# Attention turns of a fused transformer block: second normalisation, router bias, v bias and page counting rearranged

**Profiler page.** The page is one execution under the profiler, slowest core; times in us unless marked ns, Lnnn a source line. Parts: engine busy times, 40 slices in busy tenths (PEclk is TensorE's granted clock), DMA queues, the critical chain, the costliest instruction groups (busy, mean ns, idle before and its releaser), DMA issues.

```text
span 2251.1 us, 33511 instructions
## 1 busy us (share of the span) xinstructions
PE 1405.3 (62%) x10404; PEld 711.4 (32%) x10404; DVE 1232.6 (55%) x4261; ACT 750.4 (33%) x1583; POOL 1141.5 (51%) x1190
## 2 busy tenths in 40 slices
PE   3657777777777777778777864677767666600000
PEld 1223333323323323323333332455545444400000
DVE  3746776576576676676677536433333333333333
ACT  0134443343343443433444530122345444400000
POOL 1001345455455444544555567200677777777776
PEclk9678876776776776776788865788888889755555
DMA  4684444353353454444445312699999999932221
GB/s 134 205 264 127 126 130 137 121 142 118 120 167 101 127 152 128 117 135 127 120 138 157 113 50 72 208 305 291 322 340 328 328 333 330 330 99 59 58 60 54
DMA packets 291782, 381.08 MB, mean 169 GB/s; under 512 B 46466, under 2 KB 175763, under 8 KB 291476
## 3 DMA queue, kind: packets, MB, share of 16 engines
q1 hardware_dynamic: 234644, 267.71, 39.8%
q0 software_dynamic: 32768, 67.17, 9.6%
q10 hardware_dynamic: 24192, 44.05, 5.2%
HBM read 218.58 MB, written 160.18 MB: 168 GB/s over the span
## 4 chain that ended last, share of the span: by engine, by line
POOL 23%; DVE 21%; PE 21%; issue 15%; SPq 10%; DMA 8%; ACT 2%; POOLq 0%; ACTq 0%; DVEq 0%
POOL vh L1373 15%; DVE masked L538 8%; SPq L1267 6%; POOL pages L753 5%; PE bank L677 3%; DMA prob<-pages 3%; PE bank L528 2%; PE bank L849 2%; PE bank L850 2%; PE bank L614 2%; PE bank L417 2%; PE bank L406 1%; SPq L1274 1%; DMA pages<-h,pos_s 1%; DVE xn L823 1%
## 5 line engine op out<-in xcount | busy, mean ns | idle before, releaser
L1373 POOL DMA_INDIRECT vh<-results,pos_all x512 | 500.6, 978 | 316.7 <-DMA results<-v_ext 162.4
L753 POOL DMA_INDIRECT pages<-h,pos_s x512 | 499.1, 975 | 169.1 <-issue 169.1
L538 DVE CUSTOM_DVE_ANT_0 masked<-bank,cb_all 128x512 bf16<-128x512 f32 (+3 forms) x1024 | 444.3, 484 | 255.3 <-PE bank L528 254.7
L641 ACT ACTIVATE prob<-bank 128x512 f32<-128x512 f32 x640 | 347.0, 595 | 499.8 <-PE bank L626 498.0
L1383 DVE TENSOR_TENSOR vh<-vh,wts_all 128x1024 f32<-128x1024 f32 x64 | 79.2, 1238 | 398.6 <-DMA vh<-results,pos_all 398.6
L528 PE MATMUL bank<-km,qm 64*128 64x512 bf16 (+3 forms) x1024 | 193.9, 362 | 111.0 <-DVE rmax L538 75.2
L677 PE MATMUL bank<-prob,v_ext 128*32 128x512 f32 (+3 forms) x2048 | 253.5, 579 | 2.1 <-ACT prob L641 1.9
L1291 PE MATMUL bank<-c_all,prob 128*128 128x128 f32 x672 | 132.0, 328 | 158.1 <-DMA prob<-pages 157.7
L614 PE MATMUL bank<-qe,ke 64*128 64x512 bf16 (+3 forms) x1024 | 163.5, 349 | 41.9 <-ACT prob L641 31.0
L1291 PEld LDWEIGHTS bank<-c_all,prob 128*128 128x128 f32 x672 | 84.5, 162 | 201.6 <-DMA prob<-pages 191.8
L1326 PE MATMUL bank<-prob,ke 64*128 64x128 f32 x1344 | 142.0, 338 | 0.5 <-ACT ke L1318 0.5
(11 more groups left out here) (184 smaller groups left out, 1955.4 us busy)
## 6 DMA issues: line engine op xcount, KB each, us to landing
prob<-wexp SPq DMA_DIRECT2D x672, 96.0 KB
pages<-free_rows SPq DMA_DIRECT2D x42, 1024.0 KB, 8.0
prob<-pages SPq DMA_DIRECT2D x168, 256.0 KB
results<-v_ext ACTq DMA_DIRECT2D x168, 256.0 KB
qm<-q_stacks SPq DMA_DIRECT2D x64, 256.0 KB, 3.5
km<-k_stacks SPq DMA_DIRECT2D x64, 256.0 KB, 5.1
qe<-q_stacks SPq DMA_DIRECT2D x64, 256.0 KB, 3.9
ke<-k_stacks SPq DMA_DIRECT2D x64, 256.0 KB, 4.8
```

What stands on the lines that cost most here:

```text
L538: last = e.tensor_tensor_reduce(out=masked[:, g % 2, c0:c0 + (i + 1) * P], in0=MX[g % 2][:, c0:c0 + (i + 1) * P], in1=mask_w[:, S - (i + 1 ...
L641: e.activation(prob[:, slot, :], ST[g % 3][:, :], ACT.Exp, scale=SCALE).then_inc(s_exa, 1)
L753: e.indirect_dma_start(out=pages, in_=h2[:, t, :], in_offset=None, out_offset=bass.IndirectOffsetOnAxis(ap=pos_s[:, t * TOPK + k:t * TOPK ...
L1373: e.indirect_dma_start(out=y8[:, i, k, :], out_offset=None, in_=results[0:ready * 4 * GRP * P, :], in_offset=bass.IndirectOffsetOnAxis(ap= ...
```

**Starting point.**

| what | value |
|---|---|
| median of 3 executions | 2259.13 us (2256.61 to 2265.36) |
| the profiled execution's own time | 2252.93 us |
| its span | 2251.1 us |
| TensorE matmul (PE) busy | 1405.3 us, 62% |
| VectorE (DVE) busy | 1232.6 us, 55% |
| ScalarE (ACT) busy | 750.4 us, 33% |
| GpSimd (POOL) busy | 1141.5 us, 51% |
| chain that ended last | POOL 23%, DVE 21%, PE 21%, issue 15%, SP queue 10%, DMA 8%, ACT 2% |

**Reference program.**

```python
# x: (16, 512, 128); 16 heads of 8; 160 experts, top 8, inner width 64
mod = (_silu(c) @ wmod).reshape(16, 6, 1, -1)
sa, ca, ga, sb, cb, gb = (mod[:, i] for i in range(6))   # ga, gb kept at 0.25 or more in size
h = _layernorm(x) * (1 + ca) + sa
qkv = h @ qkv_w.T + qkv_b            # rope on q and k, causal softmax, out = attn @ v
x = x + ga * (out @ proj_w.T + proj_b)
h = _layernorm(x) * (1 + cb) + sb
logits = h @ router_w.T + expert_bias[None, :]
top_w, top_idx = jax.lax.top_k(_sigmoid(logits), 8)      # weights normalised, times 2.5
x = x + gb * (routed(h, top_idx, top_w) + shared(h))     # silu(h @ w_gate) @ w_down
```

**Patch.** The v bias is no longer added to v on VectorE. Since the softmax weights of a row sum to one, it is carried through the projection once, in the setup, and joins the projection's bias; v then leaves PSUM by a ScalarE copy. The router's bias row is cut into three bfloat16 parts in the setup, moved to three partitions through DRAM, and added to the logits by one bfloat16 matmul of depth 3 where a float32 one of depth 1 was. The page count takes 11 VectorE operations per sequence in place of 15; page numbers are held in rows, and two buffers alternate. In `post`, an empty step follows the measuring of the second layer norm, and the transposing of the normalised rows has a step of its own behind the step of its second half; the cut between the two parts of `post` moves from 16 to 17. `pre` is spread over 0.02 to 0.90 of the turn (it was 0.0 to 0.85), and the first part of the scatters over 0.54 to 0.99 (0.5 to 0.98).

```diff
+        eb_part = sb("eb_part", [3, NE], BF16)
...
-        rows = sb("rows", [1, 2, NE])
+        rows = sb("rows", [1, 2, 2, NE])
         filled = sb("filled", [1, NE], BF16)
         fill = sb("fill", [1, NE])
         total = sb("total", [1, NE])
-        total_i = sb("total_i", [1, NE], I32)
-        full_i = sb("full_i", [1, NE], I32)
+        newp_i = sb("newp_i", [1, NE], I32)
         newp = sb("newp", [1, NE])
-        endp = sb("endp", [1, NE])
-        cur = sb("cur", [1, NE])
+        endp = sb("endp", [1, 2, NE])
         curd = sb("curd", [1, NE])
-        nextp = sb("nextp", [1, 1])
...
+        eb_all = logit[0:1, 0:2, :].rearrange("p t k -> p (t k)").bitcast(BF16)[:, 0:3 * NE]
+        eb_cut = [eb_all[:, k * NE:(k + 1) * NE] for k in range(3)]
+        eb_left = logit[0:1, 2, :]
...
-                e.memset(nextp[:, :], float(NE)).then_inc(s_set, 1),
-                e.wait_ge(s_const, 112),
-                e.tensor_copy(cur[:, :], iota_e[0:1, :]).then_inc(s_set, 1),
+                e.memset(endp[:, 1, :], float(NE)).then_inc(s_set, 1),
+                e.wait_ge(s_const, 96),
+                e.tensor_scalar(rows[:, 0, 1, :], iota_e[0:1, :], float(P), float(P), ALU.mult, ALU.add).then_inc(s_set, 1),
...
+                              e.matmul(MA[:, 6 * NB:6 * NB + 1], col["wp"], col["bv"],
+                                       start=True, stop=True).then_inc(s_modp, 1)]},
...
+                e.tensor_scalar(bpv[:, :], MA[:, 6 * NB:6 * NB + 1], col["bp"], None, ALU.add).then_inc(s_modd, 1),
+                e.wait_ge(s_modd, 10),
+                e.tensor_scalar(ga_bp[:, :], mod[:, 2, :], bpv[:, 0:1], None, ALU.mult).then_inc(s_modd, 1),
+
+                e.tensor_copy(eb_cut[0], eb_row[:, :]).then_inc(s_eb, 1),
+                e.wait_ge(s_eb, 1),
+                e.tensor_tensor(eb_left, eb_row[:, :], eb_cut[0], ALU.subtract).then_inc(s_eb, 1),
+                e.wait_ge(s_eb, 2),
+                e.tensor_copy(eb_cut[1], eb_left).then_inc(s_eb, 1),
+                e.wait_ge(s_eb, 3),
+                e.tensor_tensor(eb_cut[2], eb_left, eb_cut[1], ALU.subtract).then_inc(s_eb, 1)]},
+            {"sp": lambda e: [
+                e.wait_ge(s_eb, 4),
+                e.dma_start(eb_d, eb_all).then_inc(s_ebd, 16),
+                e.wait_ge(s_ebd, 16),
+                e.dma_start(eb_part[:, :], eb_d[0, :].rearrange("(k e) -> k e", e=NE)).then_inc(s_ebd, 16)]},
         ]
-        MODDONE = 10
+        MODDONE = 11
...
-                pre_d.wait(e, "v", n - 1)
+                pre_p.wait(e, "T", n - 1)
...
             def v_keep(e):
                 pre_p.wait(e, "v", n)
-                pre_d.done(e.tensor_tensor(
-                    vh[:, bass.ds(n, 1), :].rearrange("p o (t d) -> p (o t) d", d=D),
-                    MA[:, :].rearrange("p (t d) -> p t d", d=D),
-                    bv_bc[:, :].rearrange("p (o d) -> p o d", o=1).broadcast_to([P, NT, D]), ALU.add), "v")
-
-            steps.insert(len(steps) - 1, {"pe": v_proj, "dve": v_keep})
+                pre_a.done(e.activation(vh[:, bass.ds(n, 1), :].rearrange("p o t -> p (o t)"), MA[:, :],
+                                        ACT.Identity), "v")
+
+            steps.insert(len(steps) - 1, {"pe": v_proj, "act": v_keep})
...
-                pre_d.wait(e, "v", n)
+                pre_a.wait(e, "v", n)
...
-            steps += [{"pe": att_turn, "dve": residual}, {"dve": measure, "pool": rs}]
+            steps += [{"pe": att_turn, "dve": residual}, {"dve": measure, "pool": rs}, {}]
...
-            steps.append({"dve": lambda e: norm(e, 1), "pe": turn, "act": modulate})
+            steps += [{"dve": lambda e: norm(e, 1)}, {"pe": turn, "act": modulate}]
 
             for half in range(2):
                 def route(e, half=half):
                     A_.wait(e, "h2T_keep" if half == 0 else "log0", n)
+                    if n == 0 and half == 0:
+                        e.wait_ge(s_ebd, 32)
                     for k in range(2):
                         t = 2 * half + k
-                        e.matmul(MB[:, k * NE:(k + 1) * NE], ones_row[:, :], eb_row[:, :], start=True, stop=False)
+                        e.matmul(MB[:, k * NE:(k + 1) * NE], onesb[0:3, :], eb_part[:, :], start=True, stop=False)
...
+            now, then = n % 2, (n + 1) % 2
             paging = (
                 ("total", lambda e: e.tensor_tensor(total[:, :], fill[:, :], MB[0:1, 0:NE], ALU.add)),
-                ("total_i", lambda e: e.tensor_scalar(total_i[:, :], total[:, :], float(P - 1), None, ALU.add)),
-                ("full_i", lambda e: e.tensor_scalar(full_i[:, :], total_i[:, :], 7, None, ALU.logical_shift_right)),
-                ("newp", lambda e: e.tensor_scalar(newp[:, :], full_i[:, :], -1.0, 0.0, ALU.add, ALU.max)),
-                ("endp", lambda e: e.tensor_tensor_scan(endp[:, :], newp[:, :], zero_row[:, :], nextp[:, :],
-                                                        ALU.add, ALU.add)),
-                ("curd0", lambda e: e.tensor_tensor(curd[:, :], endp[:, :], newp[:, :], ALU.subtract)),
-                ("jump0", lambda e: e.tensor_tensor(rows[:, 0, :], curd[:, :], cur[:, :], ALU.subtract)),
-                ("jump", lambda e: e.tensor_scalar(rows[:, 0, :], rows[:, 0, :], float(P), -float(P), ALU.mult, ALU.add)),
-                ("openrow", lambda e: e.tensor_scalar(rows[:, 1, :], cur[:, :], float(P), float(P), ALU.mult, ALU.add)),
+                ("newp_i", lambda e: e.tensor_scalar(newp_i[:, :], total[:, :], -0.5 - P / 2, 1.0 / P, ALU.add, ALU.mult)),
+                ("newp", lambda e: e.tensor_scalar(newp[:, :], newp_i[:, :], 0.0, None, ALU.max)),
+                ("endp", lambda e: e.tensor_tensor_scan(endp[:, now, :], newp[:, :], zero_row[:, :],
+                                                        endp[:, then, NE - 1:NE], ALU.add, ALU.add)),
+                ("curd0", lambda e: e.tensor_tensor(curd[:, :], endp[:, now, :], newp[:, :], ALU.subtract)),
+                ("jump", lambda e: e.scalar_tensor_tensor(out=rows[:, now, 0, :], in0=curd[:, :], scalar=float(P),
+                                                          in1=rows[:, now, 1, :], op0=ALU.mult, op1=ALU.subtract)),
                 ("filled", lambda e: e.tensor_scalar(filled[:, :], fill[:, :], -float(P), None, ALU.add)),
                 ("fill", lambda e: e.scalar_tensor_tensor(out=fill[:, :], in0=newp[:, :], scalar=-float(P),
                                                           in1=total[:, :], op0=ALU.mult, op1=ALU.add)),
-                ("curd1", lambda e: e.scalar_tensor_tensor(out=curd[:, :], in0=endp[:, :], scalar=-1.0, in1=cur[:, :],
-                                                           op0=ALU.add, op1=ALU.subtract)),
+                ("curd1", lambda e: e.scalar_tensor_tensor(out=curd[:, :], in0=endp[:, now, :], scalar=float(P),
+                                                           in1=rows[:, now, 1, :], op0=ALU.mult, op1=ALU.subtract)),
                 ("curd2", lambda e: e.scalar_tensor_tensor(out=curd[:, :], in0=newp[:, :], scalar=0.0, in1=curd[:, :],
                                                            op0=ALU.is_gt, op1=ALU.mult)),
-                ("cur", lambda e: e.tensor_tensor(cur[:, :], cur[:, :], curd[:, :], ALU.add)),
-                ("nextp", lambda e: e.tensor_copy(nextp[:, :], endp[:, NE - 1:NE])))
+                ("open", lambda e: e.tensor_tensor(rows[:, then, 1, :], rows[:, now, 1, :], curd[:, :], ALU.add)))
 
             def page_op(e, k):
                 name, f = paging[k]
                 if k == 0:
                     P_.wait(e, "cnt", n)
-                elif name not in ("openrow", "filled"):
+                    if n == 0:
+                        e.wait_ge(s_set, SETDONE)
+                elif name != "filled":
                     D_.wait(e, paging[k - 1][0], n)
                 if name == "endp":
                     wait(e, s_ends, 16 * n)
-                if name == "jump0":
+                    D_.wait(e, "curd1", n - 1)
+                if name == "filled":
                     P_.wait(e, "z1", n - 1)
                 D_.done(f(e), name)
 
             def spread(e):
                 D_.wait(e, "filled", n)
-                P_.done(e.matmul(MB[:, 0:2 * NE], ones_row[:, :], rows[:, 0:2, :].rearrange("p a k -> p (a k)"),
+                P_.done(e.matmul(MB[:, 0:2 * NE], ones_row[:, :], rows[:, now, :, :].rearrange("p a k -> p (a k)"),
...
-        HALF, SHARE = 16, 18
+        HALF, SHARE = 17, 18
...
-                streams.append((pre(i + 2), 0.0, 0.85, 0.6))
+                streams.append((pre(i + 2), 0.02, 0.90, 0.6))
...
-                streams.append((scatters(i - 2)[:SHARE], 0.5, 0.98))
+                streams.append((scatters(i - 2)[:SHARE], 0.54, 0.99))
```

More of the change, by code:

```diff
@@ L94, in run, with build @@
             step[eng_name](eng)
-def build(nc, x, wts, bvec, brow, wexp, wds, const, constb, restb, out):
+def build(nc, x, wts, brow, wexp, wds, const, constb, restb, out):
```

(44 more changed lines are left out.)

**Effect.** Faster: a run takes 3.0% less time than it did.

The changed kernel takes 2195.52 us (median of 9 executions, 2187.24 to 2204.13) against 2263.75 us of the kernel before in the same rounds (10 executions, 2256.48 to 2271.11): ratio 0.970, 95% interval 0.9675 to 0.9723. The forecast was 2200 us, between 2160 and 2250.

What follows compares the result with a forecast made beforehand. The order on TensorE and the waits in it were taken to bound a turn. Upper bound 84 + 34 = 118 us, half counted on, 59 us, so 2200 us; 8 times in 10 between 2160 and 2250 us.

Steps and rivals of the forecast that it cites:

- The wait of the transposes for the normalised rows: In the turns, TensorE's transposes wait 84 us for VectorE's second normalisation; most of this should go with a step of its own.
- other waits would grow: In the turns, TensorE's waits other than those for normalised rows, rotation and logits grow as it arrives earlier; no size given.
- the wait for the logits: A wait of TensorE in the turns, claimed to stay; no size given.
- The router's bias (34 us): Router bias matmuls on TensorE take 50.2 us; in bfloat16 60 of them take 16 us, so 34 us leave TensorE.
- The v bias and the page counts: VectorE loses the 9.6 us addition to v and four small operations a turn; matters only where TensorE waits for it.
- the wait for the rotation: TensorE's wait for the rotation in the turns, 26.6 us, claimed to stay.
- The late stores of k: Later projections make k stores reach the next maxima's loads late: 8 us a turn, 14 turns; 2371 us without gain, 2312 with.
- The granted clock: TensorE's granted clock, 0.75 in the turns, may be lower when TensorE is denser; no size given.
- The sum: Over the turns, 84 + 34 = 118 us as upper bound, half of it counted on: 59 us, so 2200 us.

**Why the prediction was right, and where its sum was not.**

**The main cause.** The change gains because three operations were made cheaper on TensorE and VectorE, which hand work to each other in every turn; these operations suffice for the gain by themselves. With them alone, in the old order, the kernel takes 2168.8 us, 4.3% less than before (interval 4.0 to 4.6%), while the whole change gives 3.0% (2.8 to 3.3%). The router bias in one bfloat16 matmul is worth 43 us alone; the v bias through the projection together with the shorter page counts is worth 52 us alone; together they give 94 us. They are not the only way to such a gain: the new placement of the second normalisation alone gives 61 us. But the two do not add, and the new shares of the turn cost some of it.

**The wait of the transposes for the normalised rows (84 us, said to be most of the gain).** It fell to 15.6 us as forecast, but the gain does not need it to fall: in the kernel with the operations alone it still measures 85.0 us, and that kernel is faster than the changed one. What its removal is worth depends on what stands beside it. In the old kernel the wait fell by 74 us, and the time by 61 (four executions between 2171 and 2212 us). Beside the new operations and with the old shares of the turn, the placement takes the time from 2168.8 us to 2173.7 us: no gain. In the changed kernel it is worth 26 us, or 30 by the ratios to the kernel before on the same chip, because there it makes good a loss. With the new operations, the old placement and the new shares the kernel takes 2221.4 us, 53 us more than with the old shares (59 by the ratios). So the placement and the operations are to a large part substitutes. The forecast had said that other waits would grow, and they did: those for the maxima from 61.8 to 94.0 us, for their split from 16.1 to 49.5, for the loads of k from 9.2 to 47.0. It had also said that the wait for the logits stays; that fell from 16.5 to 0.5 us, and with the placement alone to 0.5 as well.

**The router's bias (34 us).** Right in mechanism and near in size. Its matmuls went from 50.2 us (60 of the 64, since four came after 1350 us) to 17.8 us (all 64) of busy time. Putting float32 back into the changed kernel costs 37 us (44 by the ratios), doing it alone gains 43. It is worth more than its own matmuls, and the others are seen to shorten with it: with the float32 matmuls back, TensorE was busy 26.3 us longer in six turns (about 80 us each), and they made 14.4 of that.

**The v bias and the page counts (priced at nothing).** This is the term that was mis-sized. The forecast counted VectorE's savings only where TensorE is seen to wait, and then gave no number; they measure 52 us. VectorE's queue stands in front of what TensorE waits for: the wait for the rotation, 26.6 us before, which the forecast said would stay, is 9.3 us with this part alone. That gain is lost again once the new placement is added with the old shares (26.0 us), which fits two parts that do not add. The 1.2 us in the changed kernel are the late first stream's doing, since with that stream put back it is 26.6 us. The rotation is not the whole of it: of the 22.6 us that six turns lost with this part alone, it gave 8.6, and 11.7 were TensorE's busy time with no matmul removed. Why so little work on VectorE brings so much is thus only in part shown. How the 52 us divide between the v bias and the page counts was not tried.

**The late stores of k (the way to end slower, 8 us a turn).** The mechanism is there, its price was too high. The wait for the loads of k rose to 47.0 us, 3 us a turn. With both shares of the turn put back the kernel takes 2173.7 us, so the shifts cost about 22 us, or 15 by the ratios. The load wait is only a sign of it: with the first stream early and the scatters late it is 7.8 us and the kernel takes 2208.2 us. There TensorE waits 28.6 us for the normalised rows where it waits 10.2 with both early; the rest of those 34 us is open.

**The granted clock (the forecast said that it may fall with a denser TensorE).** It rose, from 0.73 to 0.77 over six turns and to 0.79 with the operations alone. The 768 value products in six turns, which the change does not touch, took 99.66 us before and 89.28 after.

**The sum.** 118 us halved is 59; 68 were measured (3.01% of 2263.75 us). The direction and the router's term were right; that the number is so near is partly luck. The bound left out what VectorE's savings give (52 us) and took the placement as adding to the operations, which it does not, and the shares of the turn took part of the total back. That half of the bound would be lost was a judgement, and it happened to fit.

**What to carry to other kernels.**

Where several engines pass work to each other in a fixed order, the longest named wait does not have one price: here removing 74 of its 84 us brought 61 us by itself, and about the same removal nothing beside cheaper operations. Try the kernel with the wait left in and the work made cheaper. Count the work taken from the second engine too, even at half load, if its queue stands in front of what the fullest engine waits for. Time a change of order and a change of work apart, and each shift of a schedule apart from both: here the work was worth 4.3%, the order and the shifts together took 1.3% of that back, and the shifts cost 53 to 59 us with the old placement and 15 to 22 with the new one.

**What was not expected of the hardware.**

TensorE's clock moves between its two levels, 1.2 GHz (0.50) and 2.4 GHz (1.00), many times in a turn. Six stretches of 5 us of the kernel before, the engine hardly busy in the second because it waits for the normalised rows. The columns are the window, its length, busy us (instructions) of TensorE, its weight loads, VectorE, ScalarE and GpSimd, then the granted clock, DMA share and GB/s:

```profile
675.00:680.00 5.00, 2.42 (x30) 1.12 (x25) 3.96 (x15) 2.65 (x6) 1.42 (x1) 0.94 0.12 46
680.00:685.00 5.00, 1.05 (x5) 1.06 (x6) 4.35 (x14) 0.53 (x2) 4.25 (x4) 0.50 0.08 26
685.00:690.00 5.00, 5.00 (x20) 3.38 (x19) 2.07 (x9) 1.44 (x2) 2.88 (x3) 0.50 0.18 56
690.00:695.00 5.00, 3.93 (x18) 2.23 (x18) 1.31 (x4) 1.61 (x4) 0.00 (x0) 0.50 0.39 97
695.00:700.00 5.00, 5.00 (x30) 1.36 (x29) 1.20 (x5) 1.93 (x4) 2.19 (x3) 0.51 0.06 16
700.00:705.00 5.00, 4.18 (x56) 1.94 (x48) 4.96 (x27) 3.58 (x7) 3.78 (x5) 1.00 0.77 201
```

The clock falls to 0.50 with the idle stretch and stays there for 15 us in which the engine is busy for 13.93; it is at 1.00 in the next 5 us. The Trainium skill, "TensorE: Matmul & The Clock Gate", section "Part 1: The HAM clock gate (the "warmup" mystery)", says that the half rate is the default and that activity releases it; the fall in the idle stretch agrees, and why 13.93 busy microseconds did not release it here is open. An idle stretch can thus cost more than its own length, in the matmuls at 0.50 behind it, so a kernel like this one is not priced by its idle time alone. That the clock rather than something else shortened the unchanged matmuls is inferred from the rows; no run held the clock fixed.

A piece of VectorE's second normalisation took 344 ns (median), but up to 1.9 us beside a GpSimd operation. The kernel before, start and length in us:

```profile
601.64 2.16 DVE L823 TENSOR_SCALAR xn<-xr,mv,rstd 128x128 f32<-128x128 f32 x2
602.27 1.17 POOL L440 TENSOR_TENSOR rest<-full,k_part 128x512 f32<-128x512 f32 x1
```

The mean over all 64 pieces from 100 to 1350 us was 653 ns before and 367 ns after, where the pieces no longer stand beside that subtraction. That the overlap is the cause is read from the timelines; no run moved the subtraction alone. The Trainium skill, "GPSIMD Engine Reference", section "1. Specifications", gives GpSimd's SBUF interfaces as shared with VectorE, with contention for some VectorE instructions; the two rows agree. In six turns these pieces took 16.57 us before and 6.68 us with the placement alone, so the placement relieves VectorE by as much as the v bias and the page counts do (334.74 to 325.75 us busy). The gain does not need it: with the operations alone the mean is 653 ns as well, in the fastest kernel measured.
